# A decoder layer's self-attention: key copies moved from ScalarE to VectorE, odd heads' normalization from VectorE to GpSimd

**Profile.** One profiled execution on the slowest core, in us unless ns is written; L12 is line 12 of the kernel. 1 busy time (PEld: TensorE's weight loads), 2 busy tenths in 40 slices (PEclk: granted clock), 3 DMA queues, 4 the chain that ended last, 5 costly groups with the idle time before them and its releaser, 6 DMA issues.

```text
span 1019.8 us, 17604 instructions
## 1 busy us (share of the span) xinstructions
PE 994.8 (98%) x5408; PEld 835.6 (82%) x5408; DVE 707.9 (69%) x2216; ACT 604.7 (59%) x1939; POOL 230.2 (23%) x217
## 2 busy tenths in 40 slices
PE   8998998899999999999999999999999999999998
PEld 7877776787788878888888888888888888888886
DVE  7338888799998757666665765755765865856456
ACT  3128768434443377666776766667676766767531
POOL 2604513635475310101101010101101010111100
PEclk9999999999999999999999999999999999999999
DMA  8101100344354423222212311321321321310002
GB/s 264 63 22 42 53 11 33 106 171 157 134 196 175 145 95 107 81 63 74 81 43 61 100 54 41 111 64 41 100 65 51 87 77 41 98 50 29 32 1 83
DMA packets 52597, 84.20 MB, mean 83 GB/s; under 512 B 7232, under 2 KB 14400, under 8 KB 52544
## 3 DMA queue, kind: packets, MB, share of 16 engines
q1 hardware_dynamic: 49680, 82.33, 25.2%
q10 hardware_dynamic: 2864, 1.22, 0.5%
HBM read 64.65 MB, written 18.87 MB: 82 GB/s over the span
## 4 chain that ended last, share of the span: by engine, by line
PE 86%; DVE 9%; ACT 3%; issue 2%; DMA 0%; SPq 0%; DVEq 0%; ACTq 0%
PE bank L1356 23%; PE bank L1357 22%; PE bank L1358 22%; PE bank L1600 5%; PE bank L1618 5%; PE bank L1450 2%; PE bank L1489 1%; ACT sc L666 1%; DVE r_a L1081 1%; PE bank L1459 1%; PE bank L1680 1%; PE bank L1694 1%; DVE vals L1093 1%; DVE sc L1030 1%; DMA acc<-in_x 0%
## 5 line engine op out<-in xcount | busy, mean ns | idle before, releaser
L802 ACT COPY pt<-blocks 32x128 f32<-32x128 f32 x720 | 213.6, 297 | 16.4 <-DVE blocks L1208 7.4
L450 POOL TENSOR_TENSOR bm<-maskb,pb 128x512 f32<-128x512 bf16 x64 | 75.4, 1178 | 550.0 <-DVE nmx L1179 550.0
L771 ACT ACTIVATE sc<-sc,nmx 128x128 f32<-128x128 f32 x256 | 99.8, 391 | 114.4 <-DVE nmx L1179 114.4
L1179 DVE CUSTOM_DVE_ANT_0 sc<-bank,bm 128x128 f32<-128x128 f32 x256 | 58.9, 286 | 77.2 <-issue 77.1
L1356 PE MATMUL bank<-r_x,r_a 128*128 128x512 f32 x256 | 105.1, 411 | 0.0
L1356 PE MATMUL bank<-r_q,r_o 128*128 128x512 f32 x256 | 100.9, 394 | 2.6 <-DVE r_o L1199 2.5
L1357 PE MATMUL bank<-r_x,r_a 128*128 128x512 f32 x256 | 99.9, 390 | 0.0
L1358 PE MATMUL bank<-r_x,r_a 128*128 128x512 f32 x256 | 99.9, 390 | 0.0
L1356 PE MATMUL bank<-r_q,r_c 128*128 128x512 f32 x256 | 99.8, 390 | 0.0
L1358 PE MATMUL bank<-r_q,r_o 128*128 128x512 f32 x256 | 99.7, 389 | 0.0
L1357 PE MATMUL bank<-r_q,r_o 128*128 128x512 f32 x256 | 99.6, 389 | 0.0
(11 more groups left out here) (229 smaller groups left out, 2340.8 us busy)
## 6 DMA issues: line engine op xcount, KB each, us to landing
ring<-in_xv SPq DMA_DIRECT2D x32, 256.0 KB, 2.7
ring<-in_xk SPq DMA_DIRECT2D x32, 256.0 KB, 2.8
kt<-keys SPq DMA_DIRECT2D x32, 256.0 KB, 2.6
ring<-in_xq SPq DMA_DIRECT2D x32, 256.0 KB, 3.9
ring<-in_xo SPq DMA_DIRECT2D x32, 256.0 KB, 3.8
kt_b<-keys SPq DMA_DIRECT2D x32, 256.0 KB, 2.7
ring<-in_ctx_t SPq DMA_DIRECT2D x16, 256.0 KB, 2.8
keys<-sc SPq DMA_DIRECT2D x16, 256.0 KB, 2.0
```

The costliest lines, as they stand in the source:

```text
L450: nc.gpsimd.tensor_tensor(bm[:, q % 2, :, :], maskb[:, HB * n:HB * n + HB, :], pb[:, h, :].unsqueeze(1).broadcast_to((P, HB, P)), ALU.add)\
L771: nc.scalar.activation(t, t, ACT.Exp, scale=-1.0, bias=nmx[:, 0, b:b + 1], accum_out=sums[:, 0, b:b + 1]).then_inc(xs_exp, 1)
L802: ins = nc.scalar.copy(pt_b[j * SQ:(j + 1) * SQ, :, i * SQ:(i + 1) * SQ], turned_in[i * SQ:(i + 1) * SQ, j, :, :])
L1179: nc.vector.tensor_tensor_reduce(scb[:, b, :], SX[:, b * P:(b + 1) * P], bm[:, q % 2, b, :], -1.0, BIG, ALU.add, ALU.min, nmx[:, 0, b:b + ...
```

**Timings so far.**

| | before |
|---|---|
| time, median of 3 runs | 1022.24 us (1020.61 to 1024.11) |
| profiled execution, time | 1021.58 us |
| profiled execution, span | 1019.8 us |
| PE busy | 994.8 us (98%) |
| DVE busy | 707.9 us (69%) |
| ACT busy | 604.7 us (59%) |
| POOL busy | 230.2 us (23%) |
| granted TensorE clock | 9 tenths or more in every slice |

**Computes.**

```python
x = lax.conv_general_dilated(inputs, conv_w, (1,), 'SAME', ...) + conv_b
q, k, v = jnp.split(x, 3, axis=-1)                # 8 blocks of 128 tokens, width 128 each
qh = jnp.einsum('btd,dhe->bthe', q, wq) + bq      # 16 heads of 64
kh = jnp.einsum('btd,dhe->bthe', k, wk) + bk
vh = jnp.einsum('btd,dhe->bthe', v, wv) + bv
scores = jnp.einsum('bqhe,bkhe->bhqk', qh * scale, kh)
scores = jnp.where(causal, scores, NEG_INF)
p = jax.nn.softmax(scores, axis=-1)
o = jnp.einsum('bhqk,bkhe->bqhe', p, vh)
o = jnp.einsum('bqhe,hed->bqd', o, wo) + bo
return o @ proj_w + proj_b
```

**Patch.** The copy of the keys with its bias is issued by VectorE directly behind that of the queries, in place of ScalarE behind the exponentials of the odd heads. The multiplication of the odd heads' probabilities with their reciprocals is issued by GpSimd behind that of the even heads, in place of VectorE. The semaphores that the readers wait for are the same.

```diff
@@ GpSimd, each item
                 t = sc[:, i % 2, 0, :, :]
                 nc.gpsimd.tensor_tensor(t, t, rinv[:, 0:HB].unsqueeze(2).broadcast_to((P, HB, P)), ALU.mult)\
                     .then_inc(s_even, 1)
+                pool.wait_ge(s_rcp, 2 * i + 2)
+                t = sc[:, i % 2, 1, :, :]
+                nc.gpsimd.tensor_tensor(t, t, rinv[:, HB:2 * HB].unsqueeze(2).broadcast_to((P, HB, P)), ALU.mult)\
+                    .then_inc(s_odd, 1)
@@ ScalarE
-            def kh_out(i):
-                act.wait_ge(kh_mm, i + 1)
-                nc.scalar.activation(kt_[:], J1[:, :], ACT.Identity, bias=bks[:, i % PAIRS:i % PAIRS + 1])\
-                    .then_inc(kh_sb, 1)
-            kh_out(0)
-                if i + 1 < ITEMS:
-                    kh_out(i + 1)
@@ VectorE
+            def kh_out(i):
+                dve.wait_ge(kh_mm, i + 1)
+                nc.vector.tensor_scalar(kt_[:], J1[:, :], bks[:, i % PAIRS:i % PAIRS + 1], None, ALU.add)\
+                    .then_inc(kh_sb, 1)
             qh_out(0)
+            kh_out(0)
                         if e == 0 and i + 1 < ITEMS:
                             qh_out(i + 1)
-                        if e:
-                            dve.wait_ge(s_rcp, 2 * i + 2)
-                            t = sc[:, i % 2, 1, :, :]
-                            nc.vector.tensor_tensor(t, t, rinv[:, k].unsqueeze(2).broadcast_to((P, HB, P)),
-                                                    ALU.mult).then_inc(s_odd, 1)
+                            kh_out(i + 1)
```

**Effect.** About level: a run takes 0.18% less time than it did.

The changed kernel takes 1019.04 us (median of 19 runs, 1018.65 to 1021.48) against 1020.9 us (19 runs) of the kernel before in the same sessions: ratio 0.9982, 95% interval 0.9975 to 0.9989, which is 1.8 us less (1.1 to 2.6).

What follows compares the result with a forecast made beforehand. TensorE is busy for 98% of the span, but the order of the engines in the self-attention pairs was taken to set the pace there. 1022.2 - 2.0 - 0.4 + 1.2 = 1021.0 us, range 1018.6 to 1024.0.

Steps and rivals of the forecast that it cites:

- The start: Value projections behind pair 0: they wait for the first key copy and should start about 0.4 us earlier.
- The regular items: Self-attention pairs of regular form: scores start about 0.18 us earlier in some eleven of sixteen, 2.0 us in all.
- The end: Stage's end: the odd normalization ahead of GpSimd's two last weight splits stops TensorE for about 1.2 us.
- In the middle of the stage this costs nothing: Mid-stage: odd normalization, 1.04 us on GpSimd, ends before the odd transposes want it, so it costs nothing.
- The strongest way to the other side: At 187 to 199 us, GpSimd's later splits and sums and VectorE's splits stretch 3 to 4 us: 1025.5 us; slower 0.12.

**Why the prediction was right in its outcome, and which steps missed.**

The change made the kernel 1.8 us faster (ratio 0.9982, interval 0.9975 to 0.9989), from 1020.9 to 1019.04 us. The main cause is that the keys' copy no longer stands behind ScalarE's exponentials, so TensorE's scores start earlier. With that copy alone on VectorE the ratio was 0.9985 (0.9976 to 0.9994). Moving the odd normalization as well adds little in the balance: between the traces with and without it, it is worth 1.78 us inside the stage and costs 1.48 us at and behind its end.

The stage runs in 16 items, numbered 0 to 15, each a pair of heads for half of the batch. Gains and losses below are read from the starts of TensorE's instructions, from the scores of item 0 to the first key product of the next stage behind the wait for the projection's adds; over this stretch the change took off 1.70 us.

The forecast was 1021.0 us, 1.2 us below the 1022.2 us that three runs of the kernel before had given, with no change that matters. Direction and class were right. Of the 2.0 us between forecast and measured time, 1.3 us lie in that starting value, since nineteen runs gave 1020.9 us. Against the 1.70 us of the traces the forecast change of 1.2 us is short by 0.5 us. The start gained 1.0 us more than its step gave, the regular items 0.3 us less, and the end cost 0.2 us more, so the sum is closer than its largest step because misses offset each other, and that is luck.

**The regular items: right.** The step said that a regular item becomes 0.18 us shorter because VectorE is done with the keys earlier than ScalarE was, eleven times, 2.0 us. The traces show 5.88 to 5.72 us, 0.16 us, ten such items (0.15 to 0.22 us each), and 1.7 us over items 2 to 15. The long item with the value projections gains nothing, the two with the output projections 0.01 and 0.02 us.

**The start: undersized, this step failed in its sum.** The step gave 0.4 us for the value projections behind item 0. With the key copies alone on VectorE that stretch became 0.39 us shorter (8.78 us from 9.17), as the step said; the other 0.20 us came only with the normalization moved as well, which otherwise stands on VectorE ahead of its copies of the values (these start 7.15 us behind the scores of item 0 with it and 6.39 without). Item 1, which the step left out, brought another 0.82 us. In item 1 of the kernel before, ScalarE had come late to its second four exponentials, and the key copy behind them stood at 84.08; TensorE waited 1.06 us. These lines are from the timeline before:

```profile
82.56 0.72 DVE L972 TENSOR_SCALAR qt<-bank,bqs 128x512 f32<-128x512 f32 x1
...
84.08 0.67 ACT L611 ACTIVATE kt<-bank,bks 128x512 f32<-128x512 f32 x1
...
84.43 1.78 DVE L1048 TENSOR_TENSOR sc<-sc,rinv 128x512 f32<-128x512 f32 x1
...
84.86 1.16 PE L1450 MATMUL bank<-kt,qt 64*128 64x128 f32 x16 [1.06 <-issue]
```

On VectorE the copy follows the queries' at once, wherever ScalarE stands. A term taken from one regular item says little of an irregular one; each wait of TensorE ahead of the scores had to be read by itself.

**"In the middle of the stage this costs nothing": true, but its reason did not hold.** The prediction took the odd normalization on VectorE as lying in a wait for the scores, so that moving it would give nothing. That held only as long as the scores were late. With the keys moved and the normalization left on VectorE, item 2 took 6.60 us instead of the 5.72 of the changed kernel, and from the scores of item 14 to the value product behind those of item 15 it took 0.6 us longer. The normalizations of items 1 and 14 run there beside weight splits on GpSimd, for 1.78 and 1.30 us, and the row maxima of scores that were already complete stood behind them. With the normalization moved in those two items alone, all but 0.3 us of the difference of 1.78 us was gone. So an engine that was idle before the change is not idle once its input comes earlier. The two halves of the change belong together: the keys alone gave -1.40 us in the trace, the normalization alone +1.13, both -1.70, which is 1.4 us better than their sum.

**The end: right in kind, and short of the full price.** The step said that GpSimd's last two weight splits come behind the odd normalization and stop TensorE for about 1.2 us. The stop took 0.95 us. The two splits started 1.62 us later, counted from the value product behind the scores of item 15, but took 2.50 us in place of 2.95, as VectorE no longer normalized beside them; the step had kept their length. Another 0.5 us came later, where the step had nothing. GpSimd's sums for the keys start later too, 5.68 us behind the last value product (177.35) where it was 5.03 (180.46), so its last sum of that series now runs beside VectorE's low part of a weight. That part took 0.94 us in place of 0.41, and the adds behind it, for which TensorE's next product waits, start 0.50 us later from the same count. These are the lines of the timelines before and after:

```profile
185.49 1.29 POOL L491 TENSOR_TENSOR vals<-ring 128x512 f32<-128x512 f32 x1 [2.02 <-DMA ring<-in_ctx_t]
...
194.31 1.17 POOL L517 TENSOR_TENSOR sraw<-ring,sraw 128x256 f32<-128x256 f32 x1
...
195.95 0.41 DVE L1081 TENSOR_TENSOR r_a<-sraw,r_a 128x256 fp32r<-128x256 f32 x1
...
196.89 2.47 DVE L980 TENSOR_TENSOR acc<-acc,bank 128x512 f32<-128x512 f32 x4
```

```profile
183.03 1.29 POOL L495 TENSOR_TENSOR vals<-ring 128x512 f32<-128x512 f32 x1 [1.95 <-DMA ring<-in_ctx_t]
...
192.30 1.17 POOL L521 TENSOR_TENSOR sraw<-ring,sraw 128x256 f32<-128x256 f32 x1
...
192.81 0.94 DVE L1078 TENSOR_TENSOR r_a<-sraw,r_a 128x256 fp32r<-128x256 f32 x1
...
194.28 2.47 DVE L981 TENSOR_TENSOR acc<-acc,bank 128x512 f32<-128x512 f32 x4
```

The low part took 0.94 us in both traces in which GpSimd normalizes in the last item, and 0.41 us in the five in which it does not. With the last item's normalization back on VectorE both costs were gone and the kernel took 1018.18 us against 1021.71 us of before beside it, ratio 0.9966 (0.9954 to 0.9978), so the change as made leaves about 1.7 us of its gain at the end of the stage. No run held GpSimd's sums late by themselves.

**The strongest way to the other side** (VectorE's chain of splits behind the stage stretched by 3 to 4 us) was the same mechanism as that last 0.5 us, and many times too large: at this place 0.5 us were lost.

**What to carry to other kernels.**

A wait that hides work is only as long as the late input makes it: before an input is made earlier, list what its consumer's engine does in that wait, at its longest measured duration and not at its median, since the longest one sits on the path first. Where a copy stands behind a queue of work that it does not need, the irregular rounds gain several times what the regular ones do. And a round-by-round move of work to a lightly used engine is best left out of the last round, where that engine has the next stage to prepare.

**What the runs showed of the hardware.**

**VectorE and GpSimd slow each other down when VectorE reads two operands from SBUF.** The same 128x512 float32 multiplication on VectorE takes 0.69 us with GpSimd idle and up to 1.78 us beside a GpSimd subtraction. These lines are from the timeline of the kernel before, of item 13 (GpSimd idle) and item 2:

```profile
162.78 0.69 DVE L1048 TENSOR_TENSOR sc<-sc,rinv 128x512 f32<-128x512 f32 x1
```

```profile
90.37 1.09 DVE L1048 TENSOR_TENSOR sc<-sc,rinv 128x512 f32<-128x512 f32 x1
...
91.00 1.59 POOL L466 TENSOR_TENSOR r_c<-ring,r_c 128x512 fp32r<-128x512 f32 x1
```

GpSimd pays as well. In the groups by line of the self-attention stage (busy us, mean ns of one; idle before) the weight split's subtraction takes 1565 ns on average before and 1292 ns after, where no normalization runs on VectorE beside it:

```profile
L466 POOL TENSOR_TENSOR r_c<-ring,r_c 128x512 fp32r<-128x512 f32 x9 | 14.1, 1565 | 0.7
```

```profile
L470 POOL TENSOR_TENSOR r_c<-ring,r_c 128x512 fp32r<-128x512 f32 x9 | 11.6, 1292 | 0.7
```

The one that starts second seems to pay. With the keys alone on VectorE, GpSimd's subtraction started at 83.14 and took 1.27 us; the multiplication started 0.04 us behind it and ended 0.55 us after it. In the lines of item 2 above the multiplication was first, and the subtraction took 1.59 us.

The key copy that went to VectorE reads PSUM and takes 0.74 us in all sixteen items, also beside GpSimd's multiplication (once at 104.57 to 105.31 us, beside 104.09 to 105.13 on GpSimd). The Trainium skill, GPSIMD Engine Reference, section 8, Key points, says that the two engines share their SBUF interfaces and that contention arises with VectorE instructions that have two SBUF inputs or run in a two-port mode. By that rule the multiplication, with two SBUF inputs, is hit and the copies from PSUM are not, and the traces agree: 0.69 to 1.78 us for the one, 0.72 and 0.74 us for the others.

**A gap in TensorE's work was followed by a lower clock in some executions.** Near 370 us, in the next stage, TensorE waits for VectorE. In the five traces where it had waited 1.94 to 1.99 us in one piece, the granted clock fell afterwards in three; in the two where the wait was 1.2 us (changed kernel 1.21, normalization alone 1.19) it did not. The answer by stretches of the kernel with the keys alone (window; busy of PE, PEld, DVE, ACT, POOL; granted clock; DMA share; GB/s), whose gap ends at 371.73, and of the changed kernel:

```profile
373.00:375.00 2.00, 2.00 (x6) 1.59 (x5) 0.00 (x0) 1.92 (x7) 0.00 (x0) 0.50 0.00 0
375.00:377.00 2.00, 2.00 (x11) 1.71 (x11) 0.00 (x0) 0.33 (x1) 0.00 (x0) 0.67 0.00 0
```

```profile
373.00:375.00 2.00, 2.00 (x14) 1.74 (x13) 0.00 (x0) 1.92 (x6) 0.00 (x0) 1.00 0.00 0
375.00:377.00 2.00, 2.00 (x16) 1.83 (x15) 0.99 (x9) 1.24 (x7) 0.56 (x1) 1.00 0.02 4
```

0.50 is the lower of TensorE's two levels, 1.2 of 2.4 GHz. In the three traces with the fall (keys alone, the last item's normalization back, GpSimd's in items 1 and 14) the cross-attention took 629.3 to 629.4 us, from its first exponential to its last, and in the four without it 627.8 us. These 1.6 us are a likely reason why executions of one kernel spread over about 2 to 4 us where the gap is long, while with the normalization alone all eleven lie within 1.2 us and of the changed kernel fifteen of nineteen within 1.0 us.

The executions point the same way. Of the 28 of the kernel before that ran beside the experiments, the ten with a mean granted clock of 1.000 have a median of 1020.6 us and the nine with 0.997 one of 1022.1 us. At a clock of 1.000 the kernel with the normalization alone took 1021.9 us (nine executions), 1.3 us more than before, where its trace shows 1.13 and its ratio of all executions only 0.4 us. So its loss is most likely real and hidden in the ratio by the clock. For the changed kernel the same may add some tenths to the measured 1.8 us beyond the 1.70 us of the ledger; no run here changed the gap by itself, so that share stays open.
